# Attention row maxima written as diagonal tiles by GpSimd and added to each score bank with one 512-column matmul

### What is the reference?

```python
def _L0_attn_ref(x, Q, K, VO):
    xq = jnp.einsum('btd,hrd->bthr', x, Q)
    xk = jnp.einsum('bud,hrd->buhr', x, K)
    scores = jnp.einsum('bthr,buhr->bthu', xq, xk) / sqrt(dim)
    attn = jax.nn.softmax(scores, axis=3)
    return jnp.einsum('bthu,bud,hde->bte', attn, x, VO)
...
x = _layernorm(x + _L0_attn_ref(x, L0_attn_Q, L0_attn_K, L0_attn_VO), axis=-1)
x = _layernorm(x + _L0_ffn_ref(x, L0_ffn_router_w, L0_ffn_w_gate, L0_ffn_w_up, L0_ffn_w_down, L0_ffn_ws_gate_up, L0_ffn_ws_down), axis=-1)
x = _layernorm(x + _L1_attn_ref(x, L1_attn_Wqkv, L1_attn_Wout, L1_attn_bout), axis=-1)
x = _layernorm(x + _L1_ffn_ref(x, L1_ffn_w1_w, L1_ffn_w1_s, L1_ffn_w2_w, L1_ffn_w2_s, L1_ffn_h1_w, L1_ffn_h1_s, L1_ffn_h2_w, L1_ffn_h2_s, L1_ffn_w3_w, L1_ffn_w3_s), axis=-1)
```

### What was edited?

VectorE still writes `negm`. GpSimd now multiplies the identity by it into `max_diag`, a tile of four 128x128 diagonals for each pair of heads, in two buffers. `minus_max` waits for that tile instead of `negm` and adds it with one matmul of 512 columns against ones, in place of four matmuls of 128 columns whose stationary side is `negm` broadcast. On GpSimd the tile of pair 0 is made after the rest of position 0, and that of pair p + 1 after the rest of the "values" position of pair p. `row_max` waits for `diag_sb` instead of `s_ps`. GpSimd's low halves of the weights move from the set-up into the positions of the first step.

```diff
--- before.py
+++ after.py
@@ -158,6 +158,7 @@
         V = sb("V", [P, TC, H, D + 1])
         Ex = sb("Ex", [P, 2, TC, 512])
         negm = sb("negm", [P, 2, TC, 2], BF16)
+        max_diag = sb("max_diag", [P, 2, 2, TC, P], BF16)
         rden = sb("rden", [P, 2, TC])
         acc = sb("acc", [P, TC, D])
 
@@ -276,6 +277,7 @@
         y_ps, yh_sb, yl_sb = sig("y_ps", HP), sig("yh_sb", HP), sig("yl_sb", HP)
         g_ps, negm_sb = sig("g_ps", 2 * HP), sig("negm_sb", 2 * HP)
         s_ps, ex_sb = sig("s_ps", 2 * HP), sig("ex_sb", 2 * HP)
+        diag_sb = sig("diag_sb", HP)
         v_ps, v_sb = sig("v_ps", 8), sig("v_sb", 8)
         av_ps, comb = sig("av_ps", H), sig("comb", H)
 
@@ -426,11 +428,16 @@
             nc.gpsimd.affine_select(out=grid, in_=grid, compare_op=ALU.is_ge, fill=0.0, base=HEAD_DIM1 - 1,
                                     pattern=[[HEAD_DIM1, P // HEAD_DIM1], [0, HEAD_DIM1]],
                                     channel_multiplier=-1).then_inc(const_sb.sem, 1)
-            for n, (name, c, w) in enumerate(PIECES):
-                hi, lo = w_split[name]
-                pool.wait_ge(split_hi.sem, n + 1)
-                nc.gpsimd.tensor_tensor(lo[:, c:c + w], stage_in[:, n % 4, 0:w], hi[:, c:c + w].bitcast(F32),
-                                        ALU.subtract).then_inc(split_lo.sem, 1)
+
+            def low_pieces(_, pos):
+
+                if 1 <= pos <= len(PIECES):
+                    n = pos - 1
+                    name, c, w = PIECES[n]
+                    hi, lo = w_split[name]
+                    pool.wait_ge(split_hi.sem, n + 1)
+                    nc.gpsimd.tensor_tensor(lo[:, c:c + w], stage_in[:, n % 4, 0:w], hi[:, c:c + w].bitcast(F32),
+                                            ALU.subtract).then_inc(split_lo.sem, 1)
 
             def inverse_std(b, n):
 
@@ -512,12 +519,25 @@
                     nc.gpsimd.tensor_tensor(yout[:], yout[:], rstd[:, 3, :].unsqueeze(2).to_broadcast([P, TC, D]),
                                             ALU.mult).then_inc(yout_sb.sem, 1)
 
+            def diagonal(a, p):
+
+                wait(pool, negm_sb, a, 2 * p + 2)
+                wait(pool, s_ps, a, 2 * p - 2)
+                nc.gpsimd.tensor_tensor(max_diag[:, p % 2, :, :, :],
+                                        ident_bf[:].unsqueeze(1).unsqueeze(1).to_broadcast([P, 2, TC, P]),
+                                        negm[:, p % 2, :, :].rearrange("p c j -> p j c").unsqueeze(3)
+                                        .to_broadcast([P, 2, TC, P]), ALU.mult).then_inc(diag_sb.sem, 1)
+
             def attention(part, a, p, more, between):
                 between()
+                if part == "start":
+                    diagonal(a, 0)
+                elif part == "values" and p + 1 < HP:
+                    diagonal(a, p + 1)
 
             pool.sem_inc(rlo_sb.sem, rlo_sb.credit)
             pool.wait_ge(small_ld.sem, 16 * (len(SMALL) + len(ROWS)))
-            fill(attention)
+            fill(attention, low_pieces)
             pipeline(pool, attention, mid, ffn, NB)
 
 
@@ -576,13 +596,9 @@
             def minus_max(a, p, uc):
 
                 if uc == 0:
-                    wait(pe, negm_sb, a, 2 * p + 2)
-                for j in range(2):
-                    for tc in range(TC):
-                        c = j * T + tc * P
-                        ins = mm(S[uc][:, c:c + P], negm[:, p % 2, tc, j:j + 1].to_broadcast([P, P]), ident_bf[:],
-                                 start=False, stop=(j == 1 and tc == TC - 1))
-                ins.then_inc(s_ps.sem, 1)
+                    wait(pe, diag_sb, a, p + 1)
+                mm(S[uc][:], ones_bf[:], max_diag[:, p % 2, :, :, :].rearrange("p j c t -> p (j c t)"),
+                   start=False, stop=True).then_inc(s_ps.sem, 1)
 
             def v_piece(a, n):
 
@@ -1135,7 +1151,7 @@
 
             def row_max(a, p, tc):
                 wait(dve, g_ps, a, 2 * p + tc + 1)
-                wait(dve, s_ps, a, 2 * p - 2)
+                wait(dve, diag_sb, a, p - 1)
                 v.tensor_reduce(negm[:, p % 2, tc, :], G[:].rearrange("p (j u) -> p j u", j=2), AX.X, ALU.max,
                                 negate=True).then_inc(negm_sb.sem, 1)
 
```

### What did one profiled run look like?

One profiled execution on the slowest core, in us unless ns is written; L12 is line 12 of the kernel. 1 busy time (PEld: TensorE's weight loads), 2 busy tenths in 40 slices (PEclk: granted clock), 3 DMA queues, 4 the chain that ended last, 5 costly groups with the idle time before them and its releaser, 6 DMA issues.

```text
span 2315.5 us, 55153 instructions
## 1 busy us (share of the span) xinstructions
PE 2246.0 (97%) x17386; PEld 2069.5 (89%) x17387; DVE 1556.8 (67%) x5213; ACT 1381.2 (60%) x2926; POOL 709.6 (31%) x989
## 2 busy tenths in 40 slices
PE   8899999999999999999999999999999999999975
PEld 7798998989999999999999999999999999999974
DVE  5576767677766676666766766666666766776651
ACT  4465656565666666666666666666666666666643
POOL 3142424333232232322223232222332223233223
PEclk9899999999999999999999999999999999999986
DMA  3140403123000000000000000000000000000000
GB/s 105 48 121 21 142 13 111 56 72 98 7 7 7 7 5 7 7 7 7 7 7 7 7 7 7 4 5 7 7 7 7 7 7 7 7 7 7 3 4 5
DMA packets 53732, 56.51 MB, mean 24 GB/s; under 512 B 5841, under 2 KB 51633, under 8 KB 53553
## 3 DMA queue, kind: packets, MB, share of 16 engines
q1 hardware_dynamic: 44464, 43.26, 6.4%
q10 hardware_dynamic: 9216, 12.59, 1.8%
HBM read 51.63 MB, written 4.19 MB: 24 GB/s over the span
## 4 chain that ended last, share of the span: by engine, by line
PE 92%; issue 4%; POOL 2%; DVE 1%; ACT 1%; DMA 0%; POOLq 0%; SPq 0%; DVEq 0%; ACTq 0%
PE O L616 19%; PE G L561 5%; PE S L572 5%; PE F L842 5%; PE S L573 5%; PE S L583 5%; PE S L574 5%; PE F L845 5%; PE M L699 4%; PE Y L530 3%; PE Y L532 3%; PE Y L531 3%; PE S L530 2%; PE S L531 2%; PE S L532 2%
## 5 line engine op out<-in xcount | busy, mean ns | idle before, releaser
L1139 DVE TENSOR_REDUCE negm<-G 128x2 bf16<-128x512 f32 x512 | 351.7, 687 | 288.8 <-PE G L561 283.2
L616 PE MATMUL O<-V,Ex 128*128 128x129 f32 x4096 | 500.5, 275 | 0.1
L616 PEld LDWEIGHTS O<-V,Ex 128*128 128x128 f32 x4096 | 478.8, 192 | 0.3 <-issue 0.3
L913 ACT ACTIVATE Ex<-S 128x512 f32<-128x512 f32 x512 | 277.3, 593 | 196.5 <-PE S L583 195.9
L1151 DVE SCALAR_TENSOR_TENSOR acc<-O,rden,acc 128x128 f32<-128x128 f32 x960 | 292.7, 347 | 17.1
L899 ACT ACTIVATE yh<-Y 128x512 fp32r<-128x512 f32 x256 | 152.3, 595 | 153.2 <-PE Y L532 140.8
L444 POOL TENSOR_TENSOR a2l<-FF,a2h 128x512 fp32r<-128x512 f32 x128 | 162.7, 1283 | 228.5 <-ACT a2h L1078 223.9
L572 PE MATMUL S<-yh,xh 128*128 128x512 f32 x512 | 211.9, 414 | 0.0
L1055 ACT ACTIVATE FF<-F,sh 128x256 f32<-128x256 f32 x248 | 104.0, 471 | 175.4 <-PE F L845 175.0
L561 PE MATMUL G<-xh,yh 128*128 128x256 f32 x1024 | 207.9, 285 | 0.3 <-DVE negm L1139 0.3
L1133 DVE TENSOR_TENSOR yl<-Y,yh 128x512 fp32r<-128x512 f32 x256 | 175.9, 687 | 47.6 <-ACT yh L899 47.6
(11 more groups left out here) (275 smaller groups left out, 5771.2 us busy)
## 6 DMA issues: line engine op xcount, KB each, us to landing
wgu_in<-in_wgu SPq DMA_DIRECT2D x128, 192.0 KB, 2.3
wd_in<-in_wd ACTq DMA_DIRECT2D x64, 192.0 KB, 2.5
xT_in<-in_xT SPq DMA_DIRECT2D x32, 128.0 KB, 2.1
x_res<-in_x SPq DMA_DIRECT2D x32, 128.0 KB, 2.1
out<-yout SPq DMA_DIRECT2D x32, 128.0 KB, 1.8
stage_in<-in_h SPq DMA_DIRECT2D x8, 256.0 KB, 3.3
stage_in<-in_vo SPq DMA_DIRECT2D x4, 256.0 KB, 7.0
stage_in<-in_w SPq DMA_DIRECT2D x3, 256.0 KB, 2.7
```

The lines of the kernel that those rows point to most:

```text
L616: ins = mm(O[j][:, tc * T:tc * T + D + 1], Ex[:, p % 2, uc, c:c + P], V[:, uc, h, :], start=(uc == 0), stop=(uc == TC - 1))
L913: act_do(Ex[:, p % 2, uc, :], S[uc][:], ACT.Exp, scale=SCALE).then_inc(ex_sb.sem, 1)
L1139: v.tensor_reduce(negm[:, p % 2, tc, :], G[:].rearrange("p (j u) -> p j u", j=2), AX.X, ALU.max, negate=True).then_inc(negm_sb.sem, 1)
```

### How fast was the old version?

| | before |
|---|---|
| time, median of 3 runs (lowest to highest) | 2316.93 us (2314.03 to 2318.4) |
| span of the profiled execution | 2315.5 us |
| mean granted TensorE clock of the profiled execution | 0.983 |
| TensorE busy | 2246.0 us, 97% |
| VectorE busy | 1556.8 us, 67% |
| ScalarE busy | 1381.2 us, 60% |
| GpSimd busy | 709.6 us, 31% |

### What was expected?

TensorE was taken to bound the kernel where the change acts. Stalls of 5.0 us a step times 30 steps, 150 us, less 10 us for fewer weight loads, gave 2457 us, range 2395 to 2500 us.

### Did it help?

New time over old: 1.0555, so slower.

| | before | after |
|---|---|---|
| time, median | 2317.24 us (2314.03 to 2318.4, 4 runs) | 2444.8 us (2444.4 to 2446.82, 4 runs) |
| span of the profiled execution | 2315.5 us | 2445.1 us |
| mean granted TensorE clock | 0.983 | 0.983 |
| TensorE busy | 2246.0 us, 97% | 2249.7 us, 92% |
| GpSimd busy | 709.6 us, 31% | 965.5 us, 39% |

The kernel became slower: the ratio is 1.0555, with a 95% interval of 1.054 to 1.057. TensorE has 1,535 matmuls fewer in the records and is busy for practically as long; what it gained is idle time. The first fence is from the page of the kernel after: the first two rows of the chain of waits (shares of the span), then two groups of instructions with count, busy us, mean ns, and the idle time of the engine just ahead of them with what ended it.

What follows compares the result with a forecast made beforehand.

Steps and rivals of the forecast that it cites:

- The new matmul saves little on TensorE: TensorE, per pair: eight matmuls 0.43 us, two new ones 0.46 or less; fewer weight loads may save about 10 us.
- Three pairs wait, and which: TensorE stalls for GpSimd's tile behind low halves: pair 1 1.8 us, pair 2 1.35, pair 6 1.9, in every step.
- The other five pairs have just enough slack: Pairs other than 1, 2 and 6: judged to have just enough slack for the GpSimd tile.
- The price of a wait: GpSimd multiplication estimated at 1.2 us; stalls together 5.0 us a step, times 30 steps, 150 us.
- The way to the other side: Tiles come in time everywhere, only the weight-load saving is left: 2304 us; faster by over 0.2% given chance 0.04.

Runs made afterwards that it cites:

- the kernel with the placed tiles: Kernel after, with diagonals of pairs 1 and 2 ahead of the low halves, and position 12 as low halves, diagonal of pair 6, then sum: 2305.83 us, ratio 0.9949.

### Why was the prediction right, and which term was too large?

The main cause of the 128 us: TensorE, which is busy nearly all the time, must now wait for a tile made by GpSimd, and for three of the eight pairs of heads GpSimd's program puts that tile behind work that itself waits for a late input. For pairs 1 and 2 that is a low half, for pair 6 a sum with two low halves behind it. Ahead of the new matmul TensorE stood idle 90 times, 125.9 us in all. With the same multiplications placed elsewhere in GpSimd's order, and that sum behind the low halves, the kernel took 2305.83 us instead of 2444.8.

- **The new matmul saves little on TensorE.** Right, and a little too small. It was argued from starts that eight matmuls of 128 columns and two of 512 take about the same time; the 0.05 us a pair, 10 us in all, that fewer weight loads might give back was an assumption. Two pairs of kernels that differ in the form of the matmul and the wait that goes with it measured the saving: 2459.65 against 2444.8 us with the waits, 2317.22 against 2305.83 us without, so 14.9 and 11.4 us, or 0.058 and 0.045 us a pair. The gain shows behind the pair: from its first matmul to the second one after it 0.63 us became 0.56. Whether it comes from the 1,536 fewer weight loads or from something else in the new form is not shown. The Trainium skill, "TensorE: Matmul & The Clock Gate", section "Back-to-back issue gap", gives a sustained 81 ns for a matmul of 128 columns and 131 ns for one of 512; as an estimate, that would be 0.65 us for the eight, 0.26 us for the two, and a far larger saving. The trace of the kernel before has 54 ns for one of 128 columns (0.43 us by eight) and 0.23 us for one of 512, and the measurement decides.
- **Three pairs wait, and which.** Right. Pairs 1, 2 and 6 were named, from the ends of the low halves in front of them in the trace before, and these three have the waits of the list in each of 30 steps. That the waits come back in every step holds too: the step went from 60.31 to 64.59 us. At pair 6 the late input is not that of the low halves but that of the sum ahead of them: GpSimd waited 2.28 us for it, and with the sum moved behind the low halves and the tile TensorE no longer waited there. The Trainium skill, "TensorE: Matmul & The Clock Gate", section "Architectural detail: the array is 16× 32×32, not 1× 128×128", says that each core of GpSimd takes its queue strictly first in, first out; the trace agrees, with a GpSimd that is idle for 4.37 us and then makes a low half of 0.72 us before the tile whose maxima had been ready for 1.9 us.
- **The other five pairs have just enough slack.** This was a judgement without a row. It holds for pair 7, whose tile is ready 0.8 us early, and pairs 3, 4 and 5 have more than enough, 2.1 to 2.6 us. Pair 0 has none: its tile ends 0.05 us ahead of its matmul, which starts 0.32 us behind the one before it, where 0.23 us is the pace. That is a small fourth wait of 0.09 us a step.
- **The price of a wait was too high.** The multiplication was put at 1.2 us, from f32 subtractions of the same 512 columns that took 1.27 us. It took 1.04 us. Against the pace of 0.23 us the matmuls of pairs 1, 2 and 6 came 1.65, 1.21 and 1.83 us late, where 1.8, 1.35 and 1.9 had been forecast: 4.7 instead of 5.0 us a step. The shorter multiplication alone would have taken off 0.5 us; the 0.05 to 0.06 us from the end of each tile to TensorE's start, which the sum had left out, took part of that back. Over all steps the waits are measured by the kernel that has them with the old matmuls: 2459.65 us, 142.4 above the kernel before, where 150 had been forecast. The saving of the new matmul was 14.9 us beside them instead of 10. The 7.6 and the 4.9 us together are the 12 us between the forecast of 2457 and the 2444.8 measured. The Trainium skill, "GPSIMD Engine Reference", section "Elementwise — side-by-side cycle accounting", has 4497 ns for an f32 addition of 2048 columns; a quarter of it, an estimate, is 1.12 us. The 1.04 us of the bf16 multiplication lies below it and the 1.27 us of the f32 subtractions above.
- **The way to the other side.** It was that all tiles come in time and only the saving is left, at 2304 us; with the 10 us of the forecast it would have been 2307. That did not happen in this kernel; it is what another order of GpSimd's program gave: 2305.83 us, 0.5% below the kernel before.

One expectation behind the prediction missed. With the three diagonals simply put in front, 2300 to 2315 us was expected and 2320.07 measured: at pair 6 the diagonal then pushed two low halves back by its own 1.04 us, TensorE waited for them in each of 30 steps, and the step grew by 0.58 us there. Taking that wait away as well brought 14.2 us. And the added GpSimd work is not wholly free where TensorE does not read its result: with the diagonals made and unused the kernel took 2320.86 us, 4.5 us more than before, of which about 3 us are a wait of 0.11 us for a low half in each step.

### What carries over to other kernels?

When work moves from a saturated engine to one that is a third busy, the share of busy time does not tell whether it comes in time; look at the instruction of the receiving engine directly in front of the new work, when its own input arrives, and when the saturated engine wants the result. A small gain (here 0.05 us for each of 256 pairs, 11 to 15 us) is worth less than one late hand-over a step (here 1.2 to 1.8 us in each of 30 steps, 36 to 54 us), so place the work in the receiving engine's idle time first. Moving it ahead of its neighbours makes them later by its duration, so check their readers too. And look two instructions back: what delays the new work can be an instruction ahead of its neighbour, as the sum was here.

### What had not been expected of the hardware

A GpSimd multiplication of 128x512 bf16 with two broadcast inputs took 1.04 us, an f32 subtraction of the same size 1.28 us. The runs don't separate the type from the operands' form. And 266 us more of GpSimd work left VectorE's mean reduction from a score bank where it was, at 686 ns against 687.

Another VectorE instruction was not left alone. The small `kvz` product of 128x16 took 0.23 us where GpSimd was idle, in the kernel with the placed tiles. Where it started inside the second of two low halves of GpSimd it ended 0.03 us after that low half: 0.56 us in the kernel before, 1.12 us with all three diagonals in front. These are the rows of the kernel before, of the one with the diagonals in front, and of the one with the placed tiles:

```profile
1312.02 2.54 POOL L444 TENSOR_TENSOR a2l<-FF,a2h 128x512 fp32r<-128x512 f32 x2
1314.03 0.56 DVE L1306 TENSOR_SCALAR kvz<-headmask,M 128x16 f32<-128x16 f32 x1
```

```profile
1313.73 2.53 POOL L451 TENSOR_TENSOR a2l<-FF,a2h 128x512 fp32r<-128x512 f32 x2
1315.17 1.12 DVE L1325 TENSOR_SCALAR kvz<-headmask,M 128x16 f32<-128x16 f32 x1
```

```profile
1308.58 0.74 POOL L490 TENSOR_TENSOR qf<-qmax,qe 128x256 f32<-128x256 f32 x1
1310.11 0.23 DVE L1325 TENSOR_SCALAR kvz<-headmask,M 128x16 f32<-128x16 f32 x1
```

So a mean that stays put for one kind of instruction does not say that two engines leave each other alone. No experiment was made on this by itself.
